# Head of a mixture-of-experts stage: second batch's logits and exponential ahead of the first choice, fourth norm ahead of the second choice

## The chip, the cores and the metric

The kernel runs on the 8 cores of one Trainium2 chip, each on its own 8 batches of 64. The metric is the device time in microseconds of the slowest core. "us" below are microseconds; times within a trace count from the start of the span of the core that is shown.

## The reference

x has 64 batches of 128 tokens of 128 features. Four layers follow one another, each an attention over a context and a feed-forward part, both with a layer norm ahead and a residual sum behind. Cut to the part that the change touches, the third layer:

```python
x = x + _L2_xattn_ref(_layernorm(x), ctx_1024, ...)
x = x + _L2_ffn_ref(_layernorm(x), shared_up, shared_down, routed_up, routed_down, router_w)
```

The feed-forward part `_L2_ffn_ref` is a mixture: 16 routed experts of width 64 and 2 shared ones. Each token has the softmax of 16 router logits, its 4 largest probabilities are its gates, and the hidden values of the routed experts (a GELU of the up product) are multiplied by the gates (0 for an expert that isn't chosen) before the down product. The shared experts have no gate.

## The kernel before

The kernel is written engine by engine: each engine has its own program, and semaphores order them. The eight parts (attention and feed-forward by turns) are phases. A phase has a list of head steps, the set-up of its first batches, and a list of steps, and `order_of_steps` interleaves them once for all engines: the head steps of a phase are put between the last steps of the phase before. Each engine walks this order and issues what its own function has for a step, and it executes strictly in that order. So the order of the work is written out by hand, and nothing is planned at run time.

The mixture is phase 5 (`mixture`, `k.w5`). It has 8 head steps. Steps 0 to 5 stand before the last six steps of the attention ahead of it (phase 4, `tanh_attention`), steps 6 and 7 behind its last one, which computes and adds attention's last output (product L775, additions L919 and L921). Then each of 8 batches b has four steps s = 0 to 3.

The work of one batch, with its lines:

- norm: VectorE computes statistics (`norm_begin`: stats L56, moments L58), GpSimd rstd (`norm_rstd`: L64, then a power, L66), VectorE applies them (`norm_end`: xn, L72). All batches share one buffer each for stats, moments, rstd and xn.
- `turn_x`: TensorE transposes xn (L1311) into a bank, and ScalarE copies it to xn_t (`x_out`, L1384). The turn of batch b waits for xn of b, for the copy of b - 1, and for the shift of b - 1.
- `route`: TensorE's logits from xn_t (L1315).
- The router: VectorE takes the maximum and subtracts it (`shift`: L999, L1001), GpSimd raises e to the result (`exponential`: L1005), VectorE makes probabilities (`probabilities`: total L1015, reciprocal L1016, r_p L1017), picks the largest (`choice`: maximum L1021, index L1022) and builds the gates (`gates`: r_hot L1031, L1037, L1039). Choice and gates together are `choose`.
- `product_up` on TensorE (L1325, six matrix instructions of 512 columns), `hidden` on ScalarE (GELU, L1388 and L1389), `gate` on VectorE (the gating product, L1434), `turn_h` (nine transposes, L1338) and `h_out` (copies, L1397), `product_down` (L1348), `add_out` (L1438).

Batch 0 to 2 are turned ahead: `turn_x` of batch 0 and 1 in the head, of batch 2 in step 0 of batch 0, and that of batch b + 2 in step 0 of batch b. On VectorE, in the kernel before, head step 5 has the statistics of batch 2 and then probabilities and choice of batch 0, head step 6 xn of batch 2 and the shift of batch 1, head step 7 the gating product of batch 0. In step 0 of batch b it begins the norm of batch b + 3, in step 1 come probabilities of b + 1 and the shift of b + 2, in step 2 the choice of b + 1, in step 3 xn of b + 3 and the gating product of b + 1.

Of the kernel before, what the change touches and what calls it, by code (L numbers as in the profile page):

```python
# [53 lines left out]
def norm_stats(k, dve, src, n):  # L54
    t, nc = k.norm, k.nc
    nc.vector.bn_stats(t.stats[:, :], src).then_inc(t.stats_done, 1)  # L56
    dve.wait_ge(t.stats_done, n + 1)
    nc.vector.bn_aggr(t.moments[:, :], t.stats[:, :]).then_inc(t.moments_done, 1)  # L58


def norm_rstd(k, pool, n):
    t, nc = k.norm, k.nc
    pool.wait_ge(t.moments_done, n + 1)
    nc.gpsimd.tensor_scalar(t.rstd[:, :], t.moments[:, 1:2], EPS, 1.0, ALU.add, ALU.mult).then_inc(t.var_done, 1)  # L64
    pool.wait_ge(t.var_done, n + 1)
    nc.gpsimd.tensor_tensor(t.rstd[:, :], t.rstd[:, :], k.half[:, :], ALU.pow).then_inc(t.rstd_done, 1)  # L66


def norm_apply(k, dve, dst, src, n):
    t = k.norm  # L70
    dve.wait_ge(t.rstd_done, n + 1)
    return k.nc.vector.tensor_scalar(dst, src, t.moments[:, 0:1], t.rstd[:, :], ALU.subtract, ALU.mult)  # L72
# [1200 lines left out]
def mixture(k, z, phase, me, prev, sb, sem):  # L1273
    nc = k.nc
    NB, E, W = z.nb, 16, 64
# [6 lines left out]
    n0 = NB * phase  # L1282
# [5 lines left out]
    router = Router(k, E, 4, False, (2 * NB, 16 * NB))  # L1288
# [4 lines left out]
    xt, logits = k.psum[:, 7, 0:128], k.psum[:, 7, 128:128 + E]  # L1293
# [9 lines left out]
    def turn_x(pe, b):  # L1303
        pe.wait_ge(k.norm.xn_ready, n0 + b + 1)
        if b == 0:
            take(pe, 7)
        else:

            pe.wait_ge(xt_ready, b)
            pe.wait_ge(*router.shift_done(b - 1))  # L1310
        nc.tensor.transpose(xt, k.norm.xn[:, :], k.ident).then_inc(xt_full, 1)  # L1311

    def route(pe, b):
        pe.wait_ge(xt_ready, b + 1)
        nc.tensor.matmul(logits, xn_t[b % 2][:, :], w_route, start=True, stop=True).then_inc(router.r.logits_full, 1)  # L1315

    def product_up(pe, b):
        if b == 0:
            for i in range(3):
                take(pe, i)  # L1320
        else:
            pe.wait_ge(act_done, b)
        for j in range(3):
            n = min(512, T - 512 * j)
            last = nc.tensor.matmul(up[:, j, 0:n], xn_t[b % 2][:, :], w_up[:, 512 * j:512 * j + n], start=True, stop=True)  # L1325
        last.then_inc(up_full, 1)
# [24 lines left out]
    def tensor_head(pe, j):  # L1351
        if j == 0:
            pe.wait_ge(k.loaded[phase], k.loads[phase])
        if j in (2, 5):
            turn_x(pe, j // 5)
        if j in (3, 6):
            route(pe, j // 6)
        if j == 4:
            product_up(pe, 0)

# [57 lines left out]
    def norm_begin(dve, b):  # L1418
        dve.wait_ge(*prev.x_ready(b))
        norm_stats(k, dve, k.x[:, b, :], n0 + b)  # L1420

    def norm_end(dve, b):
        if b > 0:

            dve.wait_ge(xt_full, b)
        else:
            dve.wait_ge(*prev.xn_turned)
        norm_apply(k, dve, k.norm.xn[:, :], k.x[:, b, :], n0 + b).then_inc(k.norm.xn_ready, 1)

    def gate(dve, b):  # L1430
        dve.wait_ge(act_done, b + 1)
        dve.wait_ge(*router.gates_done(b))
        routed = h[b % 2][:, 0:R].rearrange("p (e w) -> p e w", w=W)
        nc.vector.tensor_tensor(routed, routed, gates[:, :].unsqueeze(2).to_broadcast([128, E, W]), ALU.mult).then_inc(h_ready, 1)  # L1434

    def add_out(dve, b):
        dve.wait_ge(y_full, b + 1)
        nc.vector.tensor_tensor(k.x[:, b, :], k.x[:, b, :], y, ALU.add).then_inc(x_done, 1)  # L1438

    def choose(dve, b):  # L1440
        router.choice(dve, b)
        router.gates(dve, gates[:, :], b)

    def vector_head(dve, j):
        if j < 2:
            (norm_begin, norm_end)[j](dve, 0)
        if j == 2:
            norm_begin(dve, 1)
        if j == 4:
            router.shift(dve, logits, 0)  # L1450
            norm_end(dve, 1)
        if j == 5:
            norm_begin(dve, 2)
            router.probabilities(dve, 0)
            choose(dve, 0)
        if j == 6:
            norm_end(dve, 2)
            router.shift(dve, logits, 1)
        if j == 7:
            gate(dve, 0)  # L1460

    def vector_step(dve, n):
        b, s = divmod(n, SUBS)
        if b == NB:
            add_out(dve, NB - 2)
            return add_out(dve, NB - 1)
        if s == 0:
            if b >= 2:
                add_out(dve, b - 2)
            if b + 3 < NB:  # L1470
                norm_begin(dve, b + 3)
        if s == 1:
            if b + 1 < NB:
                router.probabilities(dve, b + 1)
            if b + 2 < NB:
                router.shift(dve, logits, b + 2)
        if s == 2 and b + 1 < NB:
            choose(dve, b + 1)
        if s == 3:
            if b + 3 < NB:  # L1480
                norm_end(dve, b + 3)
            if b + 1 < NB:
                gate(dve, b + 1)


    def gpsimd_head(pool, j):
        if j in (0, 2, 5):
            norm_rstd(k, pool, n0 + {0: 0, 2: 1, 5: 2}[j])
        if j in (4, 6):
            router.exponential(pool, j // 6)  # L1490

    def gpsimd_step(pool, n):
        b, s = divmod(n, SUBS)
        if s == 0 and b + 3 < NB:
            norm_rstd(k, pool, n0 + b + 3)
        if s == 1 and b + 2 < NB:
            router.exponential(pool, b + 2)

    me.heads, me.steps = 8, SUBS * NB + 1
    me.head = dict(tensor=tensor_head, scalar=scalar_head, vector=vector_head, gpsimd=gpsimd_head)  # L1500
    me.step = dict(tensor=tensor_step, scalar=scalar_step, vector=vector_step, gpsimd=gpsimd_step)
    me.released = {i: [(act_done, NB)] for i in range(3)}
    me.released |= {3: [(ht_out, 3 * NB)], 4: [(ht_out, 3 * NB)], 5: [(x_done, NB)], 7: [(xt_ready, NB), router.shift_done(NB - 1)]}
# [621 lines left out]
```

## Time and profile before

| what | us |
| --- | --- |
| median of three runs | 784.83 |
| lowest and highest | 784.33, 786.28 |
| the profiled execution, whole | 784.53 |
| its span on the slowest core (core 5) | 783.0 |
| busy in that span: TensorE, VectorE, ScalarE, GpSimd | 711.4, 483.5, 385.6, 132.7 |
| mean granted clock of core 5 | 0.966 |

The page is of core 5. The span runs from a core's first to its last instruction. The profiled execution's own time is 1.5 us longer, as it holds what lies around the span. Busy times are sums of instructions. A granted clock of 1.00 is 2.4 GHz on TensorE, one of 0.50 is 1.2 GHz. Of a timeline's line the first number is the start, the second the duration, then engine, line in the kernel, operation, and tiles written and read with shapes; in brackets stands how long the engine had been idle and what ended that.

### The profile page before, as it was taken

What the parts mean: (1) busy time and instruction counts of PE and PEld (TensorE: products, weight loads), DVE (VectorE), ACT (ScalarE), POOL (GpSimd) and SP (SyncE); (2) the same over time, 40 slices, a digit from 0 to 9 for tenths busy, and PEclk for the clock granted to TensorE, in tenths of its full rate; (3) what the DMA queues carried; (4) which work ended last, traced back from release to release, by engine and by line L of the source; (5) the groups of instructions that cost most, each with busy time, mean ns of one, the idle gap of its engine ahead of it and who ended that gap; (6) DMA issues with size and microseconds to landing.
All of it is one profiled execution on the core that took longest, in us unless ns stands there. A gap on an engine that the chain in (4) does not pass through costs nothing.

```text
span 783.0 us, 18448 instructions; the slowest of 8 cores (776.8 to 783.0 us)
## 1 busy us (share of the span) xinstructions
PE 711.4 (91%) x5797; PEld 601.0 (77%) x5797; DVE 483.5 (62%) x1381; ACT 385.6 (49%) x984; POOL 132.7 (17%) x218
## 2 busy tenths in 40 slices
PE   6998999989999799999999998798999999999854
PEld 5676999877788699999888887576777777677632
DVE  2898477698888667665334334573545656755673
ACT  2676333265565432223433433344877767666620
POOL 2210232200000121220001002651002111201110
PEclk9999799999999999999999999799999999999995
DMA  6930000000000020000000000000000000000000
GB/s 200 332 132 3 1 1 2 2 1 2 1 1 2 2 108 2 2 3 2 1 2 1 2 1 2 1 1 1 1 2 2 1 2 8 1 2 8 1 8 7
DMA packets 4373, 16.72 MB, mean 21 GB/s; under 512 B 684, under 2 KB 3309, under 8 KB 3514
## 3 DMA queue, kind: packets, MB, share of 16 engines
q1 hardware_dynamic: 4138, 15.48, 5.9%
q8 instruction: 51, 0.84, 0.4%
q14 instruction: 40, 0.33, 0.1%
q10 hardware_dynamic: 144, 0.08, 0.0%
HBM read 15.03 MB, written 0.52 MB: 20 GB/s over the span
## 4 chain that ended last, share of the span: by engine, by line
PE 67%; DVE 12%; issue 12%; ACT 5%; POOL 3%; DVEq 1%; DMA 0%; POOLq 0%; ACTq 0%
PE banks L1114 8%; PE banks L297 5%; PE banks L1126 4%; PE banks L791 4%; PE banks L237 4%; PE banks L834 3%; PE banks L219 3%; PE banks L226 3%; PE banks L223 2%; PE banks L275 2%; PE banks L320 2%; POOL r_ex L1005 2%; PE banks L811 2%; PE banks L784 2%; PE banks L1348 2%
## 5 line engine op out<-in xcount | busy, mean ns | idle before, releaser
L1114 PE MATMUL banks<-part_xn_t,w 128*128 128x128 f32 x768 | 104.2, 280 | 0.3 <-DVE part_h L1213 0.3
L1114 PEld LDWEIGHTS banks<-part_xn_t,w 128*128 128x128 f32 x768 | 95.8, 196 | 1.2 <-issue 1.2
L64 POOL TENSOR_SCALAR rstd<-moments 128x1 f32<-128x1 f32 x64 | 12.2, 190 | 457.3 <-DVE moments L58 457.0
L1126 PE MATMUL banks<-w,part_h 128*128 128x128 f32 x512 | 74.7, 279 | 0.0
L297 PE MATMUL banks<-constants,part_probs 128*77 128x128 f32 (+1 forms) x512 | 72.9, 278 | 0.2 <-issue 0.2
L297 PEld LDWEIGHTS banks<-constants,part_probs 128*77 128x77 f32 (+1 forms) x512 | 60.4, 148 | 9.4 <-issue 7.6
L1126 PEld LDWEIGHTS banks<-w,part_h 128*128 128x128 f32 x512 | 64.8, 192 | 0.9 <-issue 0.2
L1005 POOL TENSOR_TENSOR r_ex<-constants,r_shifted 128x8 f32<-128x8 f32 (+1 forms) x24 | 50.9, 2119 | 82.1 <-DVE r_shifted L1001 82.1
L642 DVE TENSOR_REDUCE part_peak<-banks 128x4 f32<-128x820 f32 (+1 forms) x48 | 44.8, 933 | 26.2 <-PE banks L275 21.3
L1226 DVE SCALAR_TENSOR_TENSOR x_all<-banks,part_gates,x_all 128x128 f32<-128x128 f32 x128 | 44.4, 347 | 22.0 <-PE banks L1126 16.9
L473 ACT ACTIVATE part_probs<-banks,part_minus_peak 128x205 f32<-128x205 f32 x128 | 53.4, 433 | 2.4 <-DVE part_minus_peak L651 2.4
L1177 ACT ACTIVATE part_silu<-banks 128x256 f32<-128x256 f32 x64 | 24.5, 383 | 52.2 <-PE banks L1114 45.7
L444 ACT ACTIVATE part_probs_t<-banks 77x512 f32<-77x512 f32 x64 | 37.9, 592 | 21.5 <-PE banks L297 21.3
L552 DVE TENSOR_TENSOR part_probs<-part_probs,part_recip 128x820 f32<-128x820 f32 (+1 forms) x48 | 45.1, 939 | 3.4
L450 ACT ACTIVATE part_probs_t<-banks 77x512 f32<-77x512 f32 (+1 forms) x64 | 38.0, 593 | 6.3 <-PE banks L297 6.3
L66 POOL TENSOR_TENSOR rstd<-rstd,constants 128x1 f32<-128x1 f32 x64 | 36.3, 567 | 10.1 <-POOL rstd L64 0.9
L834 PEld LDWEIGHTS banks<-v,part_probs_t 78*128 78x128 f32 x256 | 32.2, 192 | 7.4 <-issue 7.4
L834 PE MATMUL banks<-v,part_probs_t 78*128 78x65 f32 x256 | 32.2, 269 | 0.0
L549 DVE RECIPROCAL part_recip<-part_total 128x8 f32<-128x8 f32 (+1 forms) x64 | 12.0, 188 | 32.4 <-ACT part_probs L473 30.2
L324 PE MATMUL banks<-part_probs_t,part_v 77*64 77x128 f32 x256 | 28.8, 293 | 2.6 <-ACT part_probs_t L450 2.5
L275 PE MATMUL banks<-part_k_t,part_q_t 64*128 64x205 f32 x256 | 31.1, 360 | 0.0
L1213 DVE TENSOR_TENSOR part_h<-banks,part_silu 128x256 f32<-128x256 f32 x64 | 27.0, 421 | 6.1 <-ACT part_silu L1177 5.2
(242 smaller groups left out, 1562.4 us busy)
## 6 DMA issues: line engine op xcount, KB each, us to landing
w<-in_w SPq DMA_DIRECT2D x1, 3076.0 KB, 24.1
w<-in_w SPq DMA_DIRECT2D x1, 2064.0 KB, 12.9
w<-in_w SPq DMA_DIRECT2D x1, 2060.0 KB, 15.4
w<-in_w SPq DMA_DIRECT2D x1, 2049.5 KB, 28.3
w<-in_w SPq DMA_DIRECT2D x1, 2049.0 KB, 9.4
w<-in_w SPq DMA_DIRECT2D x1, 1160.0 KB, 30.2
x_all<-in_x SPq DMA_DIRECT2D x4, 128.0 KB, 7.0
out_x<-x_all SPq DMA_DIRECT2D x4, 128.0 KB, 1.7
```

The source lines that it names most:

```text
L275: last = nc.tensor.matmul(score[:, r, c * NK:(c + 1) * NK], q_t[par][rows, ch * S:(ch + 1) * S], k_t[par][rows, ch * NK:(ch + 1) * NK], st ...
L297: last = nc.tensor.transpose(pt[part][0:height, j * 128:(j + 1) * 128], p[:, r, keys], k.ident)
L444: nc.scalar.activation(probs_t[0:C, 0, :], pt[0][0:C, :], ACT.Copy).then_inc(t0_free, 1)
L450: nc.scalar.activation(probs_t[0:height, 1, :], pt[1][0:height, :], ACT.Copy).then_inc(t1_free, 1)
L473: last = nc.scalar.activation(p[:, r, c * NK:(c + 1) * NK], score[:, r, c * NK:(c + 1) * NK], ACT.Exp, bias=minus_peak[:, h:h + 1], scale= ...
L552: nc.vector.tensor_tensor(p, p, recip[0][:, :].rearrange("p (r s) -> p r s", r=2).unsqueeze(3).to_broadcast([S, 2, SL, NK]), ALU.mult).the ...
L642: nc.vector.tensor_reduce(peak[:, :].rearrange("p (r s) -> p r s", r=2), heads_of(raw, NK), AX, ALU.max).then_inc(peak_done, 1)
L834: last = nc.tensor.matmul(pv[:, r, c * VD:(c + 1) * VD], probs_t[gg][:, r, c * S:(c + 1) * S], v[vp][:, gg * HG + 2 * c + r, :], start=Tru ...
L1005: self.nc.gpsimd.tensor_tensor(self.ex, self.k.euler[:, 0:1].to_broadcast([128, self.e]), self.shifted, ALU.pow).then_inc(self.r.ex_ready, 1)
L1114: last = nc.tensor.matmul(up[n % UPS][:, j * 128:(j + 1) * 128], w_in[:, col:col + 128], xn_t[b % 2][:, :], start=True, stop=True)
L1126: last = nc.tensor.matmul(down[m % 2][:, i * 128:(i + 1) * 128], h[m % 4][:, (2 * i + c) * 128:(2 * i + c + 1) * 128], w_out[:, (u * PER + ...
L1226: nc.vector.scalar_tensor_tensor(out=row, in0=down[m % 2][:, i * 128:(i + 1) * 128], scalar=gates[bb % 2][:, e:e + 1], in1=row, op0=ALU.mu ...
```

## The change

The order of issue on three engines changes. On TensorE the logits of batch 1 are issued in head step 5, straight behind the turn of batch 1, instead of in head step 6. On VectorE the shift of batch 1 is issued in head step 5, between the probabilities and the choice of batch 0; the statistics of batch 3 are issued in head step 6 instead of step 0 of batch 0, and xn of batch 3 in step 0 instead of step 3. GpSimd's power for batch 1 moves to head step 5, its rstd of batch 3 to head step 6. All other batches keep their places.

```diff
--- before.py
+++ after.py
@@ -1353,8 +1353,8 @@
             pe.wait_ge(k.loaded[phase], k.loads[phase])
         if j in (2, 5):
             turn_x(pe, j // 5)
-        if j in (3, 6):
-            route(pe, j // 6)
+        if j in (3, 5):
+            route(pe, j // 5)
         if j == 4:
             product_up(pe, 0)
 
@@ -1452,10 +1452,11 @@
         if j == 5:
             norm_begin(dve, 2)
             router.probabilities(dve, 0)
+            router.shift(dve, logits, 1)
             choose(dve, 0)
         if j == 6:
             norm_end(dve, 2)
-            router.shift(dve, logits, 1)
+            norm_begin(dve, 3)
         if j == 7:
             gate(dve, 0)
 
@@ -1467,8 +1468,10 @@
         if s == 0:
             if b >= 2:
                 add_out(dve, b - 2)
-            if b + 3 < NB:
+            if b > 0 and b + 3 < NB:
                 norm_begin(dve, b + 3)
+            if b == 0:
+                norm_end(dve, 3)
         if s == 1:
             if b + 1 < NB:
                 router.probabilities(dve, b + 1)
@@ -1477,7 +1480,7 @@
         if s == 2 and b + 1 < NB:
             choose(dve, b + 1)
         if s == 3:
-            if b + 3 < NB:
+            if b > 0 and b + 3 < NB:
                 norm_end(dve, b + 3)
             if b + 1 < NB:
                 gate(dve, b + 1)
@@ -1486,12 +1489,14 @@
     def gpsimd_head(pool, j):
         if j in (0, 2, 5):
             norm_rstd(k, pool, n0 + {0: 0, 2: 1, 5: 2}[j])
-        if j in (4, 6):
-            router.exponential(pool, j // 6)
+        if j in (4, 5):
+            router.exponential(pool, j // 5)
+        if j == 6:
+            norm_rstd(k, pool, n0 + 3)
 
     def gpsimd_step(pool, n):
         b, s = divmod(n, SUBS)
-        if s == 0 and b + 3 < NB:
+        if s == 0 and b > 0 and b + 3 < NB:
             norm_rstd(k, pool, n0 + b + 3)
         if s == 1 and b + 2 < NB:
             router.exponential(pool, b + 2)
```

## Rows read from the trace of the kernel before

**Rows 1.** Windows of core 5 around the mixture head: us, engines' busy, PEclk, DMA.

```profile
488.10:491.30 3.20, 1.90 (x12) 1.44 (x12) 1.71 (x4) 2.26 (x5) 2.90 (x1) 1.00 0.00 0
491.00:492.00 1.00, 0.30 (x1) 0.14 (x1) 0.00 (x0) 0.76 (x2) 1.00 (x1) 0.68 0.00 0
495.80:501.50 5.70, 5.67 (x15) 3.63 (x16) 2.44 (x11) 1.51 (x4) 2.06 (x4) 0.50 0.01 3
501.00:502.00 1.00, 1.00 (x8) 1.00 (x7) 0.69 (x6) 1.00 (x3) 0.82 (x1) 0.70 0.00 0
```

**Rows 2.** Timeline of core 5, 484 to 492 us: start, duration, engine, line.

```profile
484.80 0.23 DVE L1017 TENSOR_SCALAR r_p<-r_ex,r_recip 128x16 f32<-128x16 f32 x1
485.14 0.18 DVE L1021 MAX8 r_top<-r_p 128x8 f32<-128x16 f32 x1
...
485.90 2.18 PE L1325 MATMUL banks<-w,part_xn_t 128*128 128x512 f32 x6 [0.31 <-ACT part_h L1389]
...
487.49 0.34 DVE L72 TENSOR_SCALAR xn<-x_all,moments,rstd 128x128 f32<-128x128 f32 x1
...
488.02 0.23 DVE L1001 TENSOR_SCALAR r_shifted<-banks,r_peak 128x16 f32<-128x16 f32 x1
488.19 1.23 DVE L1434 TENSOR_TENSOR part_h<-part_h,part_gates 128x1024 f32<-128x1024 f32 x1
...
488.40 3.79 POOL L1005 TENSOR_TENSOR r_ex<-constants,r_shifted 128x16 f32<-128x16 f32 x1 [3.28 <-DVE r_shifted L1001]
488.40 0.30 PE L1311 MATMUL banks<-constants,xn 128*128 128x128 f32 x1 [0.33 <-DVE r_shifted L1001]
...
491.14 0.30 PE L1338 MATMUL banks<-constants,part_h 128*128 128x128 f32 x1 [0.40 <-ACT part_h_t L1397]
```

**Rows 3.** Timeline of core 5, 492 to 498 us.

```profile
492.27 0.19 POOL L64 TENSOR_SCALAR rstd<-moments 128x1 f32<-128x1 f32 x1
492.29 0.17 DVE L1015 TENSOR_REDUCE r_total<-r_ex 128x1 f32<-128x16 f32 x1 [2.38 <-POOL r_ex L1005]
...
492.61 0.55 POOL L66 TENSOR_TENSOR rstd<-rstd,constants 128x1 f32<-128x1 f32 x1
492.83 0.23 DVE L1017 TENSOR_SCALAR r_p<-r_ex,r_recip 128x16 f32<-128x16 f32 x1
...
493.52 0.23 DVE L1001 TENSOR_SCALAR r_shifted<-banks,r_peak 128x16 f32<-128x16 f32 x1
493.67 0.17 DVE L1021 MAX8 r_top<-r_p 128x8 f32<-128x16 f32 x1
493.90 2.91 POOL L1005 TENSOR_TENSOR r_ex<-constants,r_shifted 128x16 f32<-128x16 f32 x1 [0.75 <-DVE r_shifted L1001]
...
494.30 0.23 DVE L1031 TENSOR_TENSOR r_hot<-constants,r_index 128x64 f32<-128x64 f32 x1
...
495.13 0.35 DVE L72 TENSOR_SCALAR xn<-x_all,moments,rstd 128x128 f32<-128x128 f32 x1
495.39 1.22 DVE L1434 TENSOR_TENSOR part_h<-part_h,part_gates 128x1024 f32<-128x1024 f32 x1
...
495.83 0.44 PE L1311 MATMUL banks<-constants,xn 128*128 128x128 f32 x1 [4.39 <-DVE xn L72]
...
496.53 0.29 DVE L56 BATCH_NORM_STATS2 stats<-x_all 128x6 f32<-128x128 f32 x1
496.92 0.18 DVE L58 BATCH_NORM_AGGREGATE moments<-stats 128x2 f32<-128x6 f32 x1
...
497.02 0.17 DVE L1015 TENSOR_REDUCE r_total<-r_ex 128x1 f32<-128x16 f32 x1
```

**Rows 4.** Timeline of core 5, 503 to 505 us, TensorE.

```profile
503.93 0.27 PE L1311 MATMUL banks<-constants,xn 128*128 128x128 f32 x1
```

**Rows 5.** Window of core 5 behind the mixture stage.

```profile
532.00:536.00 4.00, 2.44 (x22) 2.24 (x21) 1.37 (x5) 1.85 (x4) 0.82 (x3) 1.00 0.02 4
```

**Rows 6.** Span and mean granted clock of another core.

```profile
core 3: 776.8 us, clock 0.973
```

## Prediction

> **What bounds the kernel now.** I read the page first, where TensorE is busy nearly everywhere and the granted clock sags in a few slices, one of them around 490 us. So I took the windows there, on the slowest core, core 5 [rows 1]. The reader is to see a thin stretch from 488.1 to 491.3 (TensorE works 1.90 of 3.20 us, clock 1.00), the fall of the clock (0.68 is the mean of 491 to 492, so it fell at about 491.4), and from 495.8 to 501.5 full work at 0.50, which is 1.2 GHz, the lower of two levels. The mean of 0.70 from 501 to 502 puts the return at 501.6. Then the timeline of all engines on both sides of the gap, to find what ends it [rows 2, 3]. The gap of 4.39 us ahead of the turn of the fourth batch at 495.83 ends with VectorE's xn (L72) at 495.13 [rows 3]. Backwards from there VectorE's queue runs without a hole: choice of batch 1 from 493.67, shift of batch 2 at 493.52, probabilities of batch 1 from 492.29, and these wait for GpSimd's power of batch 1, which begins at 488.40 and takes 3.79 us [rows 2]. That power in its turn waited for the shift of batch 1 at 488.02, queued on VectorE behind the whole first choice. So the chain shift, power, probabilities, shift, choice, xn bounds this place. After 503.93 [rows 4], where batch 4 is turned, TensorE works almost without holes at the full clock, so what is won up to there is kept to the end of the stage.
>
> **The change, part by part.** Nothing is added or removed: the same instructions in another order on TensorE, VectorE and GpSimd. No DMA is moved, and SyncE's queue isn't touched.
>
> TensorE: the logits of batch 1 go ahead of attention's last output product instead of behind it. The order of one pair changes, the work doesn't. I cost it at nothing, since the next large group (the up product of batch 1, 485.90) has 0.31 us of idle time ahead of it that ScalarE ends [rows 2]; without that cover it would cost at most about that much. The bound from below is nothing gained.
>
> VectorE, head step 5: the shift of batch 1 comes between the probabilities and the choice of batch 0. Now r_p at 484.80 is followed by the maximum at 485.14, 0.34 later [rows 2]; with a shift between (batch 2, r_p at 492.83, maximum at 493.67) it is 0.84 [rows 3]. So the choice, attention's last two additions and the xn of batch 2 are 0.50 us later: xn at 487.99 instead of 487.49. The shift itself starts 0.69 after r_p (492.83 to 493.52), at 485.49. The power of batch 1 starts 0.38 later (493.52 to 493.90 in steady state), at 485.87 instead of 488.40. How long is it? Now 3.79 us, the next one 2.91 [rows 2, 3]. The long one began 0.21 us behind the gating product of batch 0 (L1434, 488.19 to 489.42, two operands in SBUF). The excess, 0.88, ends 0.14 short of that product's end. In the new order it lies against the choice exactly as batch 2's does now, so I take 2.91: it ends at 488.78.
>
> VectorE, head step 6: the shift is gone here and stats and moments of batch 3 come in. From xn to the next instruction it is 0.26 (495.13 to 495.39), from stats to moments 0.39, from moments to the next 0.10 [rows 3]: 0.75 in all. Gating of batch 0 starts at 487.99 + 0.75 = 488.74, against 488.19 now: 0.55 later, done at 489.97. Who waits for it: the transposes of batch 0, the last of which moves from 491.14 to 491.69 and ends at 491.99. That is no loss, as TensorE idles behind it now.
>
> GpSimd, head step 6: rstd of batch 3, queued behind the power. It can start about 488.9, when the gating product has just begun. Two bounds. If it isn't held, it takes 0.89 (492.27 to 492.61, and 0.55) and is done before the gating ends [rows 3]. If it is held as the power was, its first instruction ends at 489.97 - 0.14 + 0.19 = 490.02, the second starts 0.15 later and ends at 490.72. I take the held value, since the row nearest to it is the power that met the same product. The Trainium skill (SBUF — State Buffer, Who interferes with whom) says that a VectorE instruction with two SBUF inputs contends with a GpSimd instruction that reads SBUF. By that rule this wait is real; without it the gain would be about half a microsecond more.
>
> VectorE, step 0 and on: xn of batch 3 at 490.8 (held) or 489.97 (not held); the probabilities of batch 1 0.26 later, at 491.06, for the power has long been done; r_p 0.54 later (492.29 to 492.83), 491.60; shift of batch 2 0.69 later, 492.29; the turn of batch 3 on TensorE 0.38 behind it (488.02 to 488.40 [rows 2]), at 492.67. It now waits for this shift, no more for xn, which was issued at 490.8 and needs 0.70 to reach TensorE (495.13 to 495.83). Unheld it would be 491.8, but TensorE is free at 492.1 only. **The term is 495.83 - 492.67 = 3.16 us**, at best 3.7. At worst all that the moved logits can cost (0.31) comes off: 2.85.
>
> The clock: it falls at about 491.4, before the gap begins to matter, behind a stretch in which TensorE is 1.90 us busy of 3.20 [rows 1]. The new order puts no more work into that stretch, eight transposes even 0.55 later. So I expect the fall to stay. It comes back at about 501.6, some 5.8 us after the work resumed at 495.83. I take the same 5.8 us after 492.67. Then the whole pattern up to batch 4 only moves, and the sum stays at 3.2 us.
>
> What is late next: at the low clock TensorE itself, as now (VectorE waits for its logits). The third norm's wait at step 3 disappears with its move; norm and rstd of batch 4 on keep their places.
>
> **The sum** against the profiled execution: 784.53 - 3.2 = 781.3 us (its slowest span is 783.0, with 1.5 us around it). The median of the three runs is 0.30 us above that execution, so 784.83 - 3.2 = 781.6 us.
>
> **The rivals.**
> (a) The clock doesn't fall, or returns at once. The low clock costs TensorE half of the 5.7 us from 495.8 [rows 1], about 2.9, but VectorE then binds. Gating of batch 1 would start 1.6 us behind the maximum of 492.44 (1.72 now, with an xn inside that takes 0.26), at 494.04. From it to stats 1.14, to moments 0.39, to the total 0.10, to r_p 0.54, to the maximum 0.84, to xn 1.46 [rows 3]: 498.5, and 0.70 more to TensorE, 499.2, against 503.93 now [rows 4]. Gain 4.7, time 780.1. For: no gap is left but half a microsecond. Against: the clock fell ahead of the gap, and nothing is added there. The Trainium skill (TensorE: Matmul & The Clock Gate, Why this matters for your kernels) advises leaving no long idle gap between bursts of matmuls, lest the clock drop; by that rule, closing the gap gives this result. Chance 0.20.
> (b) The low clock lasts to 501.6 as now. Then 3.1 us more are worked at half speed, 1.6 us of the gain are lost: 783.2. For: the chip need not follow the kernel's times. Against: it returned only once the work had resumed for a while. Chance 0.12.
> (c) The power holds up the choice. In the new order it runs from 485.87 while the choice of batch 0 works. Were VectorE kept out until 488.78, r_hot would start there rather than at 486.27: 2.5 us lost, 0.7 left, 784.1. Against: r_hot at 494.30 ran its 0.23 us inside a power begun at 493.90 [rows 3]. With it I count that the change doesn't do what it says, through any other wait that keeps batch 3's turn near its old time. Chance 0.10. The Trainium skill (SBUF — State Buffer, SBUF: two separate sides) says that whichever of the two starts first keeps the shared ports for its whole instruction and the other fully blocks; that rule speaks against this change, and the trace disagrees for r_hot.
> (d) Slower: one more fall of the clock in the thin stretch behind the stage, where TensorE is 2.44 us busy of 4.00 [rows 5]. It falls there if the shift by 3 us lets the chip catch this stretch whole. That the falls differ for the same code is seen between the cores: core 3 spans 776.8 us at a mean clock of 0.973 [rows 6], core 5 783.0 at 0.966. The longest price is a low stretch as long as the one here, 10.2 us, at half speed: 5.1 lost against 3.2 won, 786.7. Against: core 5 is at full clock there now. With (b) on top it is 1.6 won and 5.1 lost, 788.3. Chance 0.06.
>
> **The numbers.** A difference of 0.3% is 2.35 us, about what a measurement of this kernel can tell from none. The forecast (3.2 won, 2.85 to 3.7 by its bounds) has 0.52, all of it faster; with (a) that is 0.72, of which I move 0.04 to the middle for the runs' own spread (784.33 to 786.28). Faster 0.68; within 0.3%: that part, (b), (c) and half of (d), 0.29; slower 0.03. The range takes in the forecast with its bounds, most of (a), whose middle is 780.1, and (b) and (c) at 784.1: 779.6 to 784.1. The likeliest case's own range is 781.1 to 782.0.
>
> **What would show it.** Right: the power of batch 1 at about 485.9 and 2.9 long; rstd of batch 3 with one instruction stretched by the gating product; batch 3 turned at about 492.7, released by the shift (L1001), with under 1 us idle ahead of it; clock 0.50 from about 491.4 to 498.5; batch 4 turned 3.2 us earlier than now; gating of batch 0 half a microsecond later. Wrong: a power of batch 1 still near 3.8; r_hot delayed behind it; a granted clock of 1.00 throughout (then 780.1); or a new low stretch between 530 and 545.

## The result and the profile after

The changed kernel takes 781.84 us (median of 6 runs, 781.45 to 782.83), the one before 784.97 us (6 runs, 784.33 to 786.28): a ratio of 0.996, with a 95% interval of 0.995 to 0.9971. That is 3.1 us, against 3.2 forecast. In many executions of the experiments below some cores ran at a lowered clock for reasons outside the kernel, so whole times are given there only of executions without that, and everything else is read on cores (or stretches) without it. In the profiled execution of the changed kernel core 3 is the slowest (the page's first line):

```profile
span 779.9 us, 18448 instructions; the slowest of 8 cores (773.7 to 779.9 us)
```

The windows of core 3 answer to those of core 5 before [rows 1]. Its head of the mixture stage begins 0.24 us later in its span than core 5's did (first power of the stage, L1005, at 481.48 against 481.24), so times below are also given from the start of that power. In a window's line stand its ends and length, the busy time of TensorE, of its weight loads, of VectorE, ScalarE and GpSimd (with the number of instructions), the granted clock, and the DMA's share and GB/s.

```profile
488.30:491.50 3.20, 1.73 (x12) 1.29 (x11) 2.14 (x7) 1.79 (x4) 2.30 (x3) 1.00 0.00 0
491.50:492.50 1.00, 0.45 (x1) 0.18 (x1) 0.61 (x4) 0.80 (x3) 0.00 (x0) 0.56 0.00 0
492.80:498.40 5.60, 5.59 (x15) 3.52 (x16) 3.77 (x16) 1.44 (x3) 3.89 (x4) 0.50 0.01 3
498.50:500.80 2.30, 2.30 (x23) 2.30 (x22) 2.05 (x5) 1.07 (x2) 2.30 (x1) 1.00 0.00 0
```

The thin stretch is as thin as it was (1.73 us busy of 3.20), the clock is still at 1.00 in it and falls in the next one (0.56 is the mean of 491.5 to 492.5, so it fell at about 491.6). It is at 0.50 while TensorE works from 492.8 to 498.4, and back at 1.00 in the next window. The timeline of core 3 shows the chain (start, duration, engine, line, operation; idle time and what ended it in brackets):

```profile
481.48 2.91 POOL L1005 TENSOR_TENSOR r_ex<-constants,r_shifted 128x16 f32<-128x16 f32 x1 [6.91 <-DVE r_shifted L1001]
...
485.03 0.23 DVE L1017 TENSOR_SCALAR r_p<-r_ex,r_recip 128x16 f32<-128x16 f32 x1
...
485.72 0.23 DVE L1001 TENSOR_SCALAR r_shifted<-banks,r_peak 128x16 f32<-128x16 f32 x1
485.87 0.17 DVE L1021 MAX8 r_top<-r_p 128x8 f32<-128x16 f32 x1
...
486.10 2.91 POOL L1005 TENSOR_TENSOR r_ex<-constants,r_shifted 128x16 f32<-128x16 f32 x1 [0.74 <-DVE r_shifted L1001]
486.13 2.18 PE L1325 MATMUL banks<-w,part_xn_t 128*128 128x512 f32 x6
...
486.49 0.23 DVE L1031 TENSOR_TENSOR r_hot<-constants,r_index 128x64 f32<-128x64 f32 x1
...
486.95 0.23 DVE L1037 TENSOR_TENSOR r_weighed<-r_hot,r_top 128x64 f32<-128x64 f32 x1 [0.23 <-DVE r_hot L1031]
...
488.05 0.34 DVE L72 TENSOR_SCALAR xn<-x_all,moments,rstd 128x128 f32<-128x128 f32 x1
...
488.87 1.23 DVE L1434 TENSOR_TENSOR part_h<-part_h,part_gates 128x1024 f32<-128x1024 f32 x1
489.09 1.05 POOL L64 TENSOR_SCALAR rstd<-moments 128x1 f32<-128x1 f32 x1
...
490.29 0.55 POOL L66 TENSOR_TENSOR rstd<-rstd,constants 128x1 f32<-128x1 f32 x1
...
490.94 0.35 DVE L72 TENSOR_SCALAR xn<-x_all,moments,rstd 128x128 f32<-128x128 f32 x1 [0.85 <-POOL rstd L66]
...
492.43 0.23 DVE L1001 TENSOR_SCALAR r_shifted<-banks,r_peak 128x16 f32<-128x16 f32 x1
...
492.81 0.45 PE L1311 MATMUL banks<-constants,xn 128*128 128x128 f32 x1 [0.55 <-DVE r_shifted L1001]
...
500.83 0.27 PE L1311 MATMUL banks<-constants,xn 128*128 128x128 f32 x1
```

Read it from above, beside [rows 2, 3]. The shift of batch 1 (485.72) now stands ahead of the choice (485.87), the power of batch 1 starts 4.62 us behind the first one instead of 7.16, and lasts 2.91 instead of 3.79. The gating product of batch 0 starts at 7.39 instead of 6.95. Right behind it GpSimd's first instruction for the rstd of batch 3 takes 1.05 us. VectorE stood idle for 0.85 us ahead of xn of batch 3 (490.94), until that rstd was done. Batch 3 is turned at 492.81, 11.33 us behind the first power, against 14.59 before: 3.26 us won. The gap ahead of it is 0.55 us, not 4.39, and the shift (L1001) ends it, not xn. Batch 4 is turned 19.35 behind the first power, against 22.69 before [rows 4]: 3.3 us. The same 3.3 us lie between the kernels at the stage's last down product, 52.7 against 56.1 us behind the first power, and at the end of the span, 298.4 against 301.8.

The clock is another matter. In the kernel before it stayed at 0.50 for 10.2 us on seven cores (6.8 on core 6), in the changed one for 6.8 us on seven cores, and on core 6 it didn't fall at all. That core turned batch 4 at 17.94 and ended 296.9 us behind its first power, the other seven at 298.2 to 298.5. It isn't the slowest core, as it began the stage at 477.55, so the metric doesn't show it.

### The profile page after: what moved, and what is told of

It reads as the page before. It is cut to its first block, busy times and chain, and to the rows that moved or that the text cites. A ratio compares the mean times of both kernels' runs of the same rounds, so it can differ in the third digit from the quotient of the medians.

```text
span 779.9 us, 18448 instructions; the slowest of 8 cores (773.7 to 779.9 us)
## 1 busy us (share of the span) xinstructions
PE 711.3 (91%) x5797; PEld 599.8 (77%) x5797; DVE 483.3 (62%) x1381; ACT 385.5 (49%) x984; POOL 132.7 (17%) x218
## 4 chain that ended last, share of the span: by engine, by line
PE 66%; DVE 12%; issue 12%; ACT 5%; POOL 3%; DVEq 1%; DMA 0%; POOLq 0%; ACTq 0%
PE banks L1114 8%; PE banks L297 5%; PE banks L1126 4%; PE banks L791 4%; PE banks L237 4%; PE banks L834 3%; PE banks L219 3%; PE banks L226 3%; PE banks L223 2%; PE banks L320 2%; PE banks L275 2%; POOL r_ex L1005 2%; PE banks L811 2%; PE banks L255 2%; PE banks L784 2%
## 5 line engine op out<-in xcount | busy, mean ns | idle before, releaser
L1005 POOL TENSOR_TENSOR r_ex<-constants,r_shifted 128x8 f32<-128x8 f32 (+1 forms) x24 | 50.0, 2082 | 77.5 <-DVE r_shifted L1001 77.5
L444 ACT ACTIVATE part_probs_t<-banks 77x512 f32<-77x512 f32 x64 | 37.9, 592 | 20.0 <-PE banks L297 19.8
L66 POOL TENSOR_TENSOR rstd<-rstd,constants 128x1 f32<-128x1 f32 x64 | 36.2, 566 | 10.1 <-POOL rstd L64 0.9
L460 ACT ACTIVATE w<-banks 128x256 f32<-128x256 f32 x32 | 12.3, 384 | 37.3 <-PE banks L325 37.3
## 6 DMA issues: line engine op xcount, KB each, us to landing
w<-in_w SPq DMA_DIRECT2D x1, 2060.0 KB, 16.7
```

The lines of the kernel that those rows point to most:

```text
L444: nc.scalar.activation(probs_t[0:C, 0, :], pt[0][0:C, :], ACT.Copy).then_inc(t0_free, 1)
L1005: self.nc.gpsimd.tensor_tensor(self.ex, self.k.euler[:, 0:1].to_broadcast([128, self.e]), self.shifted, ALU.pow).then_inc(self.r.ex_ready, 1)
```

## The experiments

The experiments are compared inside the stage, by times from the start of the stage's first power. These repeat between cores to 0.02 us, apart from what the clock's fall adds. The last column tells how long the clock was at 0.50 and when it was back at 1.00. A turn of a batch is the transpose of its xn on TensorE (L1311).

| kernel | power of batch 1: start, length | batch 3 turned | batch 4 turned | low clock: length, return |
| --- | --- | --- | --- | --- |
| before | 7.16, 3.79 | 14.59 | 22.5 to 22.7 | 10.2 (6.8 on one core), 20.0 to 20.4 |
| changed | 4.62, 2.91 | 11.33 | 19.2 to 19.4 (17.94 on one core) | 6.8, 16.7 to 17.0 (none on one) |
| shift only | 4.62, 2.91 | 12.01 | 19.6 to 19.7 (19.03 on one) | 6.8 (3.4 on one), 16.5 to 17.0 |
| norm only | 7.16, 2.91 | 13.00 | 20.0 to 20.3 | 6.8, 16.5 to 17.1 |
| gating halved | 4.62, 2.91 | 11.06 | 19.1 to 19.2 (17.67 on one) | 6.8, 16.7 to 17.0 (3.4, 13.7 on one) |
| filler | 4.62, 2.91 | 11.33 | 17.94 | stays at 1.00 |
| before with filler | 7.16, 3.79 | 14.59 | 19.89 | stays at 1.00 |
| gating first | 4.62, 2.91 | 11.56 | 19.4 to 19.5 | 6.8, 16.7 to 17.0 |
| filler and halved | 4.62, 2.91 | 11.06 | 17.67 | stays at 1.00 |

**Shift only.** The kernel before, with logits, shift and power of batch 1 moved, the norm of batch 3 not:

```diff
-        if j in (3, 6):
-            route(pe, j // 6)
+        if j in (3, 5):
+            route(pe, j // 5)
...
             router.probabilities(dve, 0)
+            router.shift(dve, logits, 1)
             choose(dve, 0)
...
-        if j in (4, 6):
-            router.exponential(pool, j // 6)
+        if j in (4, 5):
+            router.exponential(pool, j // 5)
```

> Only the first part of the change: logits, shift and power of batch 1 ahead of the first choice; norm and rstd of batch 3 stay where they were (step 0 and step 3). My theory (the chain power, probabilities, shift, choice, xn): the power of batch 1 starts near 485.9 in the frame of core 5 of the kernel before and lasts 2.9 us, as no gating product stands at its start; batch 2's shift comes at 491.1, but xn of batch 3 still stands behind the second choice at 492.7, so batch 3 is turned at 493.4, released by xn (L72). Gain 2.4 us, near 782.5. Rival, only the two parts together bring anything because the turn needs both the shift of batch 2 and xn of batch 3: gain under 0.5 us. Rival, the move of the norm does the work: gain under 1 us here.

The timeline of core 0, both powers, the turns of batches 3 and 4, and a window:

```profile
479.93 2.91 POOL L1005 TENSOR_TENSOR r_ex<-constants,r_shifted 128x16 f32<-128x16 f32 x1 [6.91 <-DVE r_shifted L1001]
...
484.55 2.91 POOL L1005 TENSOR_TENSOR r_ex<-constants,r_shifted 128x16 f32<-128x16 f32 x1 [0.74 <-DVE r_shifted L1001]
...
491.95 0.45 PE L1311 MATMUL banks<-constants,xn 128*128 128x128 f32 x1 [1.89 <-DVE xn L72]
...
499.59 0.27 PE L1311 MATMUL banks<-constants,xn 128*128 128x128 f32 x1
```

```profile
496.90:499.90 3.00, 3.00 (x28) 3.00 (x27) 2.57 (x9) 1.70 (x5) 2.60 (x1) 1.00 0.00 0
```

Batch 3 is turned 12.02 us behind the first power, 2.6 us earlier than before (2.4 expected), and xn ends TensorE's wait of 1.89 us: the place that was expected, while the rival "only together" would have left it near 14.6. Batch 4 comes at 19.66, 3.0 us earlier than before: nearly 0.5 more than at batch 3, because the clock is back at 1.00 some 5 us behind the turn (496.8, the window), not 5.8 as before. So this part alone gives most of the 3.3. It ends 298.6 to 298.8 us behind the first power (297.9 on one core), 0.3 behind the changed kernel. Its one whole time is 781.24 us (782.5 expected), so no whole time shows that the second part adds anything; the times inside the stage do.

**Norm only.** The other part alone, with the shift of batch 1 behind xn of batch 2, ahead of the statistics of batch 3:

```diff
         if j == 6:
             norm_end(dve, 2)
             router.shift(dve, logits, 1)
+            norm_begin(dve, 3)
...
+            if b == 0:
+                norm_end(dve, 3)
```

> Only the second part: norm and rstd of batch 3 ahead of the second choice, xn in step 0; logits, shift and power of batch 1 where they were. Theory: the power of batch 1 starts at 488.4 as before. The gating product now starts about 0.3 us after it (stats and moments stand between), so it should last 2.9 us instead of 3.8; rstd of batch 3 is queued behind it and is ready at 492.3, xn of batch 3 and the probabilities follow, shift of batch 2 at 493.8, turn of batch 3 at 494.2 released by the shift (L1001). Gain 1.6 us, near 783.4. If the power is held by the gating product all the same (3.8 us long), gain 0.7 us, near 784.3. The two parts alone would then sum to more than the whole (4.0 against 3.1). Rival, the parts only work together: no gain here either.

Core 1, with the gating product and xn of batch 3 as well:

```profile
479.82 2.91 POOL L1005 TENSOR_TENSOR r_ex<-constants,r_shifted 128x16 f32<-128x16 f32 x1 [6.91 <-DVE r_shifted L1001]
...
486.97 2.91 POOL L1005 TENSOR_TENSOR r_ex<-constants,r_shifted 128x16 f32<-128x16 f32 x1 [3.28 <-DVE r_shifted L1001]
...
487.30 1.23 DVE L1434 TENSOR_TENSOR part_h<-part_h,part_gates 128x1024 f32<-128x1024 f32 x1
...
490.95 0.35 DVE L72 TENSOR_SCALAR xn<-x_all,moments,rstd 128x128 f32<-128x128 f32 x1 [2.43 <-POOL rstd L66]
...
492.82 0.45 PE L1311 MATMUL banks<-constants,xn 128*128 128x128 f32 x1 [2.13 <-DVE r_shifted L1001]
...
500.01 0.27 PE L1311 MATMUL banks<-constants,xn 128*128 128x128 f32 x1
```

```profile
496.80:499.90 3.10, 3.10 (x30) 3.10 (x30) 2.14 (x10) 2.17 (x4) 2.19 (x2) 1.00 0.02 5
```

The power of batch 1 starts where it did before, 7.15 behind the first, but now 0.33 us ahead of the gating product instead of 0.21 behind it, and it lasts 2.91. Batch 3 is turned at 13.00, 1.6 us earlier, as expected, and batch 4 at 20.19, which is 2.4 earlier. The two parts alone win 2.6 and 1.6 us at batch 3, together 3.3. The 0.9 us that they share is the lengthening of the power (3.79 against 2.91), which each of them takes away. At batch 4 they win 3.0 and 2.4, and together still 3.3: here the clock was back at 496.7, 3.9 us behind the turn, so a later turn meets less of the low clock. It ends 299.3 to 300.5 us behind the first power, and no whole time of it can be given.

**Gating halved.** The changed kernel, with the gating product of batch 0 as two instructions:

```diff
+        if b == 0:
+            nc.vector.tensor_tensor(routed[:, 0:8, :], routed[:, 0:8, :], wide[:, 0:8, :], ALU.mult)
+            return nc.vector.tensor_tensor(routed[:, 8:16, :], routed[:, 8:16, :], wide[:, 8:16, :], ALU.mult).then_inc(h_ready, 1)
```

> The changed kernel with the gating product of batch 0 as two instructions of 512 elements instead of one of 1024. It tells what stretches GpSimd's first rstd instruction of batch 3 to 1.05 us (0.19 everywhere else in the stage). Theory, it is held by the VectorE instruction with two SBUF operands that runs at its start: it is let go at the end of the first half, about 0.4 us long, and the second one (the power, 0.55 alone) is then stretched by the second half instead; xn of batch 3 comes about 0.3 us earlier, time 0 to 0.3 us below the changed kernel. Rival, it waits for something else (moments arriving late, GpSimd itself): it stays at 1.05 us, time unchanged.

Core 1, the first power, both halves on VectorE, both rstd instructions on GpSimd, xn and the turn of batch 3:

```profile
478.99 2.91 POOL L1005 TENSOR_TENSOR r_ex<-constants,r_shifted 128x16 f32<-128x16 f32 x1 [6.91 <-DVE r_shifted L1001]
...
486.38 0.69 DVE L1436 TENSOR_TENSOR part_h<-part_h,part_gates 128x512 f32<-128x512 f32 x1
486.60 0.52 POOL L64 TENSOR_SCALAR rstd<-moments 128x1 f32<-128x1 f32 x1
...
486.99 0.68 DVE L1437 TENSOR_TENSOR part_h<-part_h,part_gates 128x512 f32<-128x512 f32 x1
...
487.27 0.81 POOL L66 TENSOR_TENSOR rstd<-rstd,constants 128x1 f32<-128x1 f32 x1
...
488.18 0.34 DVE L72 TENSOR_SCALAR xn<-x_all,moments,rstd 128x128 f32<-128x128 f32 x1 [0.51 <-POOL rstd L66]
...
490.05 0.45 PE L1311 MATMUL banks<-constants,xn 128*128 128x128 f32 x1 [0.21 <-DVE r_shifted L1001]
```

The first rstd instruction starts 0.22 us into the first half and is 0.52 us long (1.05 in the changed kernel, 0.19 when nothing runs beside it). It ends 0.05 us after the first half. The second one begins inside the second half and takes 0.81 instead of 0.55. The rival needed 1.05. So it is the gating product that holds GpSimd, and each half does so only while it runs: in all four cases (the power of batch 1 before, rstd in the changed kernel, both halves here) the excess over the length without it ends 0.14 or 0.15 us short of the VectorE instruction's end. Batch 3 is turned at 11.06, 0.27 us earlier. Nothing of that is left at the end on three of the four cores read: they end at 298.6 to 298.8, and the clock is at 0.50 for 6.8 us in the last stage on them (3.4 us in the changed kernel). The two whole times are 781.75 and 782.12 us.

**Filler.** The changed kernel, with matmuls whose results are not used in TensorE's holes:

```diff
+    def filler(pe, n):
+        pe.wait_ge(*prev.x_ready(NB - 1))
+        nc.tensor.matmul(k.psum[:, 6, 0:n], xn_t[1][:, :], w_up[:, 0:n], start=True, stop=True)
...
             turn_x(pe, 2)
+            filler(pe, 256)
...
+        if s == 1 and b == 0:
+            filler(pe, 256)
...
+        if b == 0 and s in (2, 3):
+            filler(pe, 128)
```

> The changed kernel with four extra matmuls of 128 to 256 columns into an unused bank in the holes of TensorE between the up product of batch 1 and the turn of batch 3 (added work, its results are not used). It tells what the low clock costs here. Theory: the clock falls because TensorE works little in that stretch, so with the holes filled it stays at 1.00 on most cores; then VectorE binds and the stage is 1.5 us shorter than in the changed kernel, near 780.3, with batch 4 turned at 499.3 in the frame of core 5 of before. Rival, the clock falls for another reason or the filler is too little: clock 0.50 as in the changed kernel, time the same or up to 0.3 us longer. Rival, the low clock costs its whole half of the work (2.9 us): near 779.

Core 1, the first power and the turns of batches 3 and 4:

```profile
477.93 2.91 POOL L1005 TENSOR_TENSOR r_ex<-constants,r_shifted 128x16 f32<-128x16 f32 x1 [6.91 <-DVE r_shifted L1001]
...
489.26 0.30 PE L1311 MATMUL banks<-constants,xn 128*128 128x128 f32 x1 [0.41 <-DVE r_shifted L1001]
...
495.87 0.30 PE L1311 MATMUL banks<-constants,xn 128*128 128x128 f32 x1 [0.54 <-DVE xn L72]
```

On none of the 8 cores does the clock fall in the stage, and batch 4 is turned 17.94 us behind the first power, 1.4 us ahead of the changed kernel's 19.35 and released by xn: VectorE binds. That is the time of the prediction's rival (a) (499.2, which is 18.0), and the third reading of the expectation, the whole half, is out. Core 6 of the changed kernel, on which the clock didn't fall, has the same 17.94 without a filler.

But not every core keeps this gain to the end. All eight can be read from the first power on. Four end 297.0 to 297.1 us behind it (changed kernel 298.2 to 298.5 and 296.9, before 301.4 to 301.8), one 298.8, three 301.4 to 301.8. Of the three that end late and the four that end early, here is one each: the window some 252 us behind the first power, the last addition of the kernel, and the span, first of core 6, then of core 7.

```profile
731.70:738.40 6.70, 6.30 (x37) 5.27 (x38) 2.69 (x6) 3.67 (x15) 0.00 (x0) 0.50 0.01 2
...
775.45 0.29 DVE L1781 TENSOR_TENSOR x_all<-x_all,banks 128x128 f32<-128x128 f32 x1 [3.54 <-PE banks L1820]
...
core 6: 780.7 us, clock 0.975
```

```profile
729.80:736.50 6.70, 5.94 (x58) 5.15 (x57) 4.04 (x8) 4.50 (x17) 0.00 (x0) 1.00 0.01 4
...
770.71 0.29 DVE L1781 TENSOR_TENSOR x_all<-x_all,banks 128x128 f32<-128x128 f32 x1 [3.54 <-PE banks L1820]
...
core 7: 774.5 us, clock 0.980
```

Core 6 is at 0.50 for 6.7 us there, core 7 at 1.00 in the same place of the program. From its first power (479.28 and 477.39) core 6 takes 296.2 us to the last addition and core 7 293.3: 2.9 us apart, nearly all of it from that stretch. To the end it is 301.4 and 297.1, 4.3 us apart. So about two thirds of the difference go with the clock. The other 1.5 us lie behind the last addition, where only the store of the last output and the program's end are left (5.3 us on core 6, 3.8 on core 7, and as on core 6 on the other two late cores); why that takes longer on them is open. One whole time is 784.94 us, as long as the kernel before. A gain of 4.7 us against the kernel before inside the stage is so lost on some cores, and the slowest core is what counts.

**Before with filler.** The kernel before with the same `filler`, 256 columns behind `turn_x`, 128 in the next two steps, and four of 512 in the gap of 4.4 us:

```diff
+        if b == 0 and s == 3:
+            for i in range(4):
+                filler(pe, 512)
```

> The kernel before, with extra matmuls (results unused) in its holes between the up product of batch 1 and the turn of batch 3, four of 512 columns among them in the gap of 4.4 us. It measures the low clock of the old order by itself. Times from the start of the first power of the stage: batch 3 is turned at 14.6 as before. Theory: the clock stays at 1.00, so batch 4 is turned 5.2 us later, near 19.8 instead of 22.6, gain 2.8 us inside the stage, since VectorE would be ready at 19.3. Rival, the clock falls all the same: 22.6 and no gain. For the whole kernel up to 2.8 us, but the fall of the clock near the end (about 250 us later) can take it back on some cores, as it did on three of the cores with the filler in the new order.

Core 3, first power and turns of batches 3 and 4:

```profile
479.30 2.91 POOL L1005 TENSOR_TENSOR r_ex<-constants,r_shifted 128x16 f32<-128x16 f32 x1 [6.91 <-DVE r_shifted L1001]
...
493.89 0.30 PE L1311 MATMUL banks<-constants,xn 128*128 128x128 f32 x1 [0.86 <-DVE xn L72]
...
499.19 0.27 PE L1311 MATMUL banks<-constants,xn 128*128 128x128 f32 x1
```

Batch 3 is turned at 14.59, as without the filler, and batch 4 at 19.89, expected 19.8. The low clock costs the old order 2.7 us at batch 4. Six cores end 298.9 to 299.4 us behind the first power, which keeps 2.0 to 2.7 us of it, two at 302.0 and 302.1: there up to 1.5 us are lost by the last addition and 1.5 more behind it. Three whole times are 782.45, 782.71 and 784.82 us (the kernel before: 784.33 to 786.28).

**Gating first.** The changed kernel with the gating product of batch 0 ahead of the statistics of batch 3:

```diff
             norm_end(dve, 2)
-            norm_begin(dve, 3)
-        if j == 7:
             gate(dve, 0)
+        if j == 7:
+            norm_begin(dve, 3)
```

> The changed kernel with the gating product of batch 0 ahead of stats and moments of batch 3 instead of behind them. It tells whether the hold of GpSimd's rstd by the gating product costs time in the changed kernel. Times from the start of the first power: gating at 6.83 instead of 7.39, rstd's first instruction 0.19 us long (not 1.05) at 8.7, xn of batch 3 at 9.7, turn of batch 3 at 11.6 against 11.33. So the hold goes and the time gets 0.2 us worse, since the gating product's 1.2 us then stands ahead of the norm on VectorE: the hold cost less than what it overlapped. Rival, the hold is a cost of its own: turn of batch 3 before 11.3.

Core 0, first power, gating, rstd's first instruction and turn of batch 3:

```profile
481.45 2.91 POOL L1005 TENSOR_TENSOR r_ex<-constants,r_shifted 128x16 f32<-128x16 f32 x1 [6.90 <-DVE r_shifted L1001]
...
488.28 1.22 DVE L1434 TENSOR_TENSOR part_h<-part_h,part_gates 128x1024 f32<-128x1024 f32 x1
...
490.15 0.19 POOL L64 TENSOR_SCALAR rstd<-moments 128x1 f32<-128x1 f32 x1 [1.17 <-DVE moments L58]
...
493.01 0.45 PE L1311 MATMUL banks<-constants,xn 128*128 128x128 f32 x1 [1.42 <-DVE r_shifted L1001]
```

Rstd's first instruction is 0.19 us long again, and the turn still comes 0.23 us later (11.56). The hold is real, but the time under it is used. The two whole times, 782.41 and 781.91 us, don't differ from the changed kernel's.

**Filler and halved.** Both edits in the changed kernel.

> The changed kernel with the filler and the halved gating product together. Times from the start of the first power: batch 3 turned at 11.06 as with the halved product, no fall of the clock in the stage, batch 4 turned at 17.7 (17.94 with the filler alone), last down product's end at 51.1 (52.7 in the changed kernel). If VectorE binds behind batch 3 as I think, the 0.27 us won at batch 3 are kept to batch 4. Rival, TensorE binds with the filler: batch 4 stays at 17.94. Whole kernel: 780 at best; cores on which the clock falls for longer near the end stay near 783.

Core 5, first power, turns of batches 3 and 4:

```profile
479.59 2.91 POOL L1005 TENSOR_TENSOR r_ex<-constants,r_shifted 128x16 f32<-128x16 f32 x1 [6.91 <-DVE r_shifted L1001]
...
490.64 0.30 PE L1311 MATMUL banks<-constants,xn 128*128 128x128 f32 x1
...
497.25 0.30 PE L1311 MATMUL banks<-constants,xn 128*128 128x128 f32 x1 [0.54 <-DVE xn L72]
```

No fall of the clock, 11.05 and 17.66 (17.94 with the filler alone): the 0.27 us of the halved product are kept, since VectorE is what binds behind batch 3. The last down product ends at 50.8, expected 51.1, 1.9 us ahead of the changed kernel. Of these 1.9 us some 0.7 are left at the last addition, which starts 293.8 to 294.0 us behind the first power on all eight cores (changed kernel 294.5 to 294.7, 293.2 on core 6). Five cores end at 297.6 to 297.8 and three at 298.7 to 298.9, again by what lies behind the last addition. The one whole time is 782.27 us. So neither this nor the halved product alone (781.75 and 782.12 us in two runs) is shown to beat the changed kernel's 781.84.

## Why the prediction was right

The chain that was to be shortened, and what it is worth at the turn of batch 3, were right. The clock's return came at the forecast time by luck: the rule that gave it doesn't hold in the experiments. Point by point:

- The power of batch 1: 4.63 us behind the first and 2.91 long forecast, 4.62 and 2.91 measured. Norm only shows why it had been long: with the start moved to the other side of the gating product's it is 2.91 in the old place too.
- The hold of rstd of batch 3: forecast as held, its first instruction to end 8.78 us behind the first power. It ended at 8.66. The halved product shows the cause. Without the hold I forecast half a microsecond more; this wasn't tried at the same place, as the orders that avoid it (gating first, halved) change other things, and they give -0.23 and +0.27 us.
- The turn of batch 3: 11.43 forecast, 11.33 measured, released by the shift as said. The gain is 3.26 us where 3.16 was the sum.
- A small miss inside: one instruction of the choice of batch 0 (486.95) follows r_hot by 0.46 us instead of 0.33, and the gating product was still 0.11 us earlier than the 7.50 I worked out, because attention's additions followed the choice 0.28 us closer than before. The forecast had both spacings unchanged.
- Logits of batch 1 at no cost: the up product starts at 486.13, 4.65 us behind the first power, 4.66 before. Right.
- The clock: fall expected at about 10.1 and return at 17.2 us behind the first power; 10.1 and 17.0 measured. But the return was taken as 5.8 us behind the turn of batch 3, from one case, and that step is wrong. By it the clock would have come back at 17.8 with the shift alone (turn at 12.02) and at 18.8 with the norm alone (turn at 13.00). It came back at 16.9 in both, 4.9 and 3.9 us behind the turn, as in the changed kernel, where the turn is at 11.33. So the return didn't follow the turn between 11.06 and 13.00; the low stretch was 6.8 us long on nearly all cores in all of these, and 10.2 us in the kernel before, where TensorE idled for 4.39 us inside it. That the forecast's 5.8 fits the changed kernel (5.6 measured) is luck. What sets the length isn't shown.
- Rival (a) was worked out rightly as a time inside the stage (shown by the filler and by core 6 of the changed kernel, which kept it to its end). As a time of the kernel it wasn't reached: 780.1 assumed that every core keeps it, and with the filler three didn't. Rival (d) didn't happen: no core has a low stretch at 530 to 545. One of 3.4 us lies some 250 us behind the first power, in the last stage, in both kernels (not on core 6 of the changed one); only in the experiments is it longer on some cores. Rivals (b) and (c) didn't happen: the clock was back 3.4 us earlier than before, and r_hot ran its 0.23 us inside the power.
- A VectorE product with two operands in SBUF held a GpSimd instruction that reads SBUF: 1.05 us instead of 0.19. That agrees with the Trainium skill (SBUF — State Buffer, Who interferes with whom), by which such a pair contends. In the other direction the trace disagrees with the Trainium skill (SBUF — State Buffer, SBUF: two separate sides): by it the one of the two that starts first keeps the shared ports for its whole instruction, but r_hot (0.23 us) ran inside GpSimd's power, and in norm only the gating product began 0.33 us into the power and took its usual 1.23 us.
- The Trainium skill's advice against long idle gaps between bursts (TensorE: Matmul & The Clock Gate, Why this matters for your kernels) would have given rival (a). The gap was closed to 0.55 us, and the clock fell on 7 of 8 cores all the same: here the trace doesn't bear it out as enough.

What stays open: what sets how long the clock stays low, in this stage and in the last one, where with the filler it was low for 6.8 us on some cores and not at all on others at the same instructions, and why the end behind the last addition takes 1.2 to 1.5 us more on some cores. The experiments show what it costs, not what decides it.

## What to carry to other kernels

Where a slow instruction on one engine (here GpSimd's power of 2.9 us) stands between two short pieces of another engine's work, issue its input first and the work that doesn't need its result behind it: it then runs under that work. Before costing a move, look what the moved instruction will run beside; the same power cost 0.9 us more only because a two-operand VectorE product was running at its start, and the move handed that hold on to another instruction. And a gain inside a stage is worth only what the slowest core keeps to the end: where the granted clock falls somewhere behind, compare cores, not only times. A time at which the clock comes back, read in one order of the work, isn't to be moved along with the work: a second order has to show it first.

## What the runs showed of the hardware that was not expected

Filling TensorE's holes with useless matmuls kept the clock at 1.00 through the stage on all 8 cores of the profiled execution in each of three kernels (filler, before with filler, both edits) and won 1.4 to 2.7 us inside the stage, although the added work does nothing for the result. Between two VectorE instructions that follow each other without a pause, GpSimd gets in: the held instruction ended 0.05 us behind the first half, while the second half was already running (started at 486.99, the hold ended at 487.12). The clock's low stretch in the stage was 6.8 us long on nearly all cores whether batch 3 was turned at 11.06 or at 13.00. And the same program, in the same execution, differed by 4.3 us between two cores behind the same point: 2.9 us by the last addition, where their granted clocks differed on the way, and 1.5 us in what lies behind it.
